# Lead-in of a graph-and-Mamba kernel: the folded bias on VectorE and TensorE, the support copies on ScalarE

## What was changed

The two PSUM reads of each support tile (`read_support`) move from VectorE's program to ScalarE's, as activations with Copy. In VectorE's program `read_support(q)` stood behind `apply_tok(q + 2)`; in ScalarE's it stands behind `rstd_tok(q + 3)`. The folded bias was 64 one-column products, 4 for each of 16 columns. Now VectorE multiplies W_in's four blocks of 128 x 2048 by b_fc1 per partition and adds them up in `wsum`, which lies in the buffer `du`, and TensorE makes 16 one-column products of it with a column of ones. SyncE's program is not touched.

```diff
+        wsum = du[:, :, :].rearrange("p e t -> p (e t)")
...
+            def read_support(q, t, stored):        # on ScalarE
+                act.wait_ge(s_mm, q + 1)
+                if stored is not None:
+                    act.wait_ge(s_stored[t], stored)
+                for b in range(2):
+                    src = s_bank[t][b]
+                    act.activation(sout[t].rearrange("p a f -> p (a f)")[:, b * 512:b * 512 + 512],
+                                   src[:, :], ACT.Copy).then_inc(s_out, 1)
...
-            with act.Fori(1, n_grp // 2 - 1) as j:
+            with act.Fori(2, n_grp // 2 - 1) as j:
                 rstd_tok(j * 2 + 1, 1)
+                read_support(j * 2 - 2, 0, j * 16 - 16)
                 read_transposed(j * 2, 0, j * 2 - 1)
                 rstd_tok(j * 2 + 2, 0)
+                read_support(j * 2 - 1, 1, j * 16 - 16)
                 read_transposed(j * 2 + 1, 1, j * 2)
...
             with dve.Fori(2, n_grp // 2 - 1) as j:
                 stats_tok(j * 2 + 1, 1, j * 16 + 16)
                 apply_tok(j * 2 + 1, 1)
-                read_support(j * 2 - 1, 1, j * 16 - 16)
                 stats_tok(j * 2 + 2, 0, j * 16 + 32)
                 apply_tok(j * 2 + 2, 0)
-                read_support(j * 2, 0, j * 16)
...
+            dve.wait_ge(w_big, SP_BIG)
+            for k in range(DMT):
+                by = cols[:, C_B1 + k:C_B1 + k + 1]
+                if k == 0:
+                    dve.tensor_scalar(wsum, win[:, k, :], by, None, ALU.mult).then_inc(bias_sum, 1)
+                else:
+                    dve.wait_ge(bias_sum, k)
+                    dve.scalar_tensor_tensor(wsum, win[:, k, :], by, wsum, ALU.mult, ALU.add).then_inc(bias_sum, 1)
...
+                    pe.wait_ge(bias_sum, DMT)
                     for e in range(2 * E):
-                        for k in range(DMT):
-                            ins = pe.matmul(dst[:, e:e + 1], win[:, k, e * P:(e + 1) * P],
-                                            cols[:, C_B1 + k:C_B1 + k + 1], start=(k == 0), stop=(k == DMT - 1))
+                        ins = pe.matmul(dst[:, e:e + 1], wsum[:, e * P:(e + 1) * P], one[:, :], start=True, stop=True)
```

More of the change, by code:

```diff
@@ L275, in graph_mamba_program @@
         s_stored = [sem("s_stored0"), sem("s_stored1")]
+        bias_sum = sem("bias_sum")
         fold_mm = sem("fold_mm")
@@ L569, in _ @@
             read_transposed(1, 1, None)
-            with act.Fori(1, n_grp // 2 - 1) as j:
+            rstd_tok(3, 1)
+            read_support(0, 0, None)
+            read_transposed(2, 0, 1)
+            rstd_tok(4, 0)
+            read_support(1, 1, None)
+            read_transposed(3, 1, 2)
+            with act.Fori(2, n_grp // 2 - 1) as j:
                 rstd_tok(j * 2 + 1, 1)
+                read_support(j * 2 - 2, 0, j * 16 - 16)
                 read_transposed(j * 2, 0, j * 2 - 1)
                 rstd_tok(j * 2 + 2, 0)
+                read_support(j * 2 - 1, 1, j * 16 - 16)
                 read_transposed(j * 2 + 1, 1, j * 2)
             rstd_tok(n_grp - 1, 1)
+            read_support(n_grp - 4, 0, 8 * (n_grp - 4))
             read_transposed(n_grp - 2, 0, n_grp - 3)
+            read_support(n_grp - 3, 1, 8 * (n_grp - 4))
             read_transposed(n_grp - 1, 1, n_grp - 2)
+            read_support(n_grp - 2, 0, 8 * (n_grp - 2))
+            read_support(n_grp - 1, 1, 8 * (n_grp - 2))
             for n in range(FOLDS):
@@ L799, in apply_tok @@
                                       ALU.subtract, ALU.mult).then_inc(s_xn, 1)
[L801 to L808, removed]
             stats_tok(0, 0, 16)
@@ L816, in _ @@
             apply_tok(2, 0)
-            read_support(0, 0, None)
             stats_tok(3, 1, 32)
             apply_tok(3, 1)
-            read_support(1, 1, None)
             stats_tok(4, 0, 48)
             apply_tok(4, 0)
-            read_support(2, 0, 16)
             with dve.Fori(2, n_grp // 2 - 1) as j:
@@ L826, in _ @@
                 apply_tok(j * 2 + 1, 1)
-                read_support(j * 2 - 1, 1, j * 16 - 16)
                 stats_tok(j * 2 + 2, 0, j * 16 + 32)
                 apply_tok(j * 2 + 2, 0)
-                read_support(j * 2, 0, j * 16)
             stats_tok(n_grp - 1, 1, n_grp // 2 * 16)
             apply_tok(n_grp - 1, 1)
-            read_support(n_grp - 3, 1, 8 * (n_grp - 4))
-            read_support(n_grp - 2, 0, 8 * (n_grp - 2))
-            read_support(n_grp - 1, 1, 8 * (n_grp - 2))
             dve.wait_ge(w_small, SP_SMALL)
             dve.wait_ge(st_zero, 2)
+            dve.wait_ge(w_big, SP_BIG)
[6 more added lines that the diff above has]
+                    dve.scalar_tensor_tensor(wsum, win[:, k, :], by, wsum, ALU.mult, ALU.add).then_inc(bias_sum, 1)
             def read_gnn(s, h):
```

## The computation

```python
x = x + adj @ (layernorm(x) @ gnn_weight) + gnn_bias        # x 8192x256, adj 8192x8192
h = layernorm(x) @ W_fc1.T + b_fc1                          # 8192x512
u, z = split(h @ W_in.T)                                    # 8192x1024 each
u = silu(causal_conv4(u) + conv_b)
dt, B, C = split(u @ W_xproj.T); delta = softplus(dt @ W_dt.T + b_dt)
y = selective_scan(u, delta, A, B, C) + u * D               # 16 states per channel
x = x + ((y * silu(z)) @ W_out.T) @ W_fc2.T + b_fc2
```

## The kernel as it stood

| what | value |
|---|---|
| time, median of 3 | 4654.78 us (4651.02 to 4660.83) |
| time of the profiled execution | 4652.19 us |
| its span in the trace | 4650.4 us |
| PE, DVE, ACT, POOL busy, share of the span | 92%, 89%, 75%, 82% |
| 60 to 90 us: PE, DVE, ACT busy in each 10 us | 9.23 to 9.26, 8.71, 2.95 us |
| granted clock of PE, 130 to 146 us | 1.00 |
| the same, 146 to 150 us | 0.64 |
| the same, 150 to 160 us | 0.50 |
| the same, 160 to 180 us | 0.72 |
| the same, 180 to 220 us | 1.00 |

### Profiler output for the unedited kernel

One profiled execution on the slowest core, in us unless ns is written; L12 is line 12 of the kernel. 1 busy time (PEld: TensorE's weight loads), 2 busy tenths in 40 slices (PEclk: granted clock), 3 DMA queues, 4 the chain that ended last, 5 costly groups with the idle time before them and its releaser, 6 DMA issues.

```text
span 4650.4 us, 86685 instructions
## 1 busy us (share of the span) xinstructions
PE 4296.5 (92%) x22400; PEld 3631.6 (78%) x22400; DVE 4128.6 (89%) x5136; ACT 3493.5 (75%) x9388; POOL 3822.2 (82%) x3211
## 2 busy tenths in 40 slices
PE   7999999999999999999999999999999999999974
PEld 6878888787878878787887878788787878878753
DVE  6039999999999999999999989999999999999999
ACT  2058877777887777788777878878787887878785
POOL 1048889888888988888898888889888888888887
PEclk9899999999999999999999999999999999999976
DMA  6443343344333334433333444333344333334300
GB/s 237 156 157 127 122 132 119 115 150 140 125 119 132 119 119 150 138 127 119 129 119 122 150 131 131 122 119 123 129 150 129 129 122 122 125 129 150 98 1 5
DMA packets 311109, 585.93 MB, mean 126 GB/s; under 512 B 34736, under 2 KB 34992, under 8 KB 309968
## 3 DMA queue, kind: packets, MB, share of 16 engines
q1 hardware_dynamic: 310480, 578.99, 38.1%
HBM read 562.08 MB, written 16.78 MB: 124 GB/s over the span
## 4 chain that ended last, share of the span: by engine, by line
PE 41%; POOL 19%; issue 17%; DVE 14%; ACT 8%; DVEq 1%; DMA 0%; POOLq 0%; ACTq 0%; SPq 0%
POOL bx L459 14%; PE g L1074 13%; PE m L1175 9%; PE m L1202 9%; DVE hx L860 8%; PE y L1094 5%; DVE pr L869 3%; POOL pr L474 2%; ACT bc L738 2%; ACT hx L605 2%; PE m L1224 1%; PE m L1127 1%; POOL delta L495 1%; PE m L1119 1%; POOL bx L466 1%
## 5 line engine op out<-in xcount | busy, mean ns | idle before, releaser
L860 DVE TENSOR_TENSOR_SCAN hx<-hx,bx 128x512 f32<-128x512 f32 x2048 | 2494.8, 1218 | 184.2 <-ACT hx L605 171.4
L459 POOL TENSOR_TENSOR bx<-du,bc 128x1024 f32<-128x1024 f32 x1024 | 2435.3, 2378 | 81.5 <-DVE hx L860 65.0
L1074 PE MATMUL g<-adj_sb,sup_sb 128*128 128x256 f32 x8192 | 1972.3, 386 | 1.4 <-DVE x1n L849 1.1
L605 ACT ACTIVATE hx<-delta,a_neg 128x256 f32<-128x256 f32 x4096 | 1789.7, 469 | 66.2
L1074 PEld LDWEIGHTS g<-adj_sb,sup_sb 128*128 128x128 f32 x8192 | 1526.8, 194 | 211.7 <-issue 21.2
L869 DVE TENSOR_TENSOR pr<-hx,bc 128x512 f32<-128x512 f32 x2048 | 1378.1, 673 | 74.9 <-PE y L1094 74.9
L1094 PE MATMUL y<-ident,pr 128*128 128x128 f32 x5632 | 778.9, 282 | 128.0 <-POOL pr L474 74.5
L1094 PEld LDWEIGHTS y<-ident,pr 128*128 128x128 f32 x5632 | 682.0, 145 | 234.6 <-POOL pr L474 99.4
L474 POOL TENSOR_TENSOR pr<-pr 128x512 f32<-128x512 f32 x640 | 815.6, 1274 | 11.6 <-DVE pr L869 10.9
L601 ACT ACTIVATE state<-hx 128x2 f32<-128x2 f32 x2044 | 339.7, 166 | 580.6 <-DVE pr L869 559.4
L1175 PE MATMUL m<-uraw,taps 128*128 128x256 f32 x2048 | 466.9, 380 | 41.3 <-ACT u L647 41.3
(11 more groups left out here) (96 smaller groups left out, 3187.2 us busy)
## 6 DMA issues: line engine op xcount, KB each, us to landing
adj_sb<-adj_g SPq DMA_DIRECT2D x1024, 256.0 KB, 2.8
sup_sb<-support SPq DMA_DIRECT2D x1024, 256.0 KB, 3.3
delta<-x_tok SPq DMA_DIRECT2D x16, 512.0 KB, 3.8
support<-ysb SPq DMA_DIRECT2D x16, 512.0 KB, 2.9
xin<-x_fm SPq DMA_DIRECT2D x32, 256.0 KB, 2.6
out<-ob SPq DMA_DIRECT2D x32, 256.0 KB, 2.0
bc<-w_in_t SPq DMA_DIRECT2D x2, 2048.0 KB, 11.0
bx<-w_out SPq DMA_DIRECT2D x2, 1024.0 KB, 9.4
```

The costliest lines, as they stand in the source:

```text
L459: pool.tensor_tensor(bx[:, k:k + 2, :].rearrange("p s (a t) -> p (s a) t", a=2), v, bc[:, 0, np_:np_ + 2, :].rearrange("p s (a t) -> p (s ...
L605: ins = act.activation(hx_bank[i % HX_RING][:, a * T:(a + 1) * T], delta[:, d, :], ACT.Exp, scale=a_neg[:, n:n + 1])
L860: dve.tensor_tensor_scan(hx, hx, bx[:, i % BX_RING, :], 0.0, ALU.mult, ALU.add).then_inc(scan_done, 1)
L1074: ins = pe.matmul(g_bank[:, f * T:(f + 1) * T], sup_sb[:, r % RING, kt % KL * F + f * P:kt % KL * F + (f + 1) * P], adj_sb[:, r % RING, kt ...
```

## Timing with the edit

About level: a run takes 0.22% more time than it did.

| what | before | after |
|---|---|---|
| median of 22 runs each | 4650.22 us | 4660.55 us |
| ratio, 95% interval | | 1.0022 [1.0016, 1.0027] |
| time of the profiled execution | 4652.19 us | 4658.08 us |
| its span in the trace | 4650.4 us | 4656.3 us |
| folds begin on TensorE | 101.47 us | 131.45 us |

The kernel is 10.3 us slower by the medians, and 5.9 in the span of the profiled executions. The folds begin 29.98 us later, the bias fold is 19.68 us shorter, and the first graph product, on which everything else waits, is read 10.58 us later.

A forecast was written before the change was run, and what follows sets the result against it. The lead-in, in series ahead of everything else, was to decide, its support stage paced by a closed loop of 7.8 us a tile. 33 us lost and 21 saved made 12 slower: 4667 us, range 4652 to 4684.

The forecast's parts named there:

- the two large terms: Lead-in: 31 us more from the support stage's closed loop, and 19 us saved in the bias fold.
- two small terms: Lead-in: 2 to 3 us saved in the first graph product, 2 us lost to TensorE's lower clock in the support stage.
- The main cause of the loss: Support stage: a closed loop puts one load's whole way in each tile, 7.8 us against 4.92, 31 us more.
- The bias fold: TensorE in the lead-in: from 23.30 to 4.5 us with a quarter of the records, saving 19 us.
- The lead-in reaches the end in full: The lead-in runs in series ahead of everything else, so its 33 us lost and 21 saved reach the end.
- The step that failed: Graph product behind the bias fold: 58.30 us to about 55.5 without the low clock, 2 to 3 us saved.
- The term of 2 us for a lower clock in the support stage: Support stage: TensorE, under 60% busy, may lose clock, for 2 us more.
- The way to the other side: Support stage: loads landing in 2.6 us make turns 6.8, loss about 20, time 4654 us; within 0.2% 0.27, faster 0.10.

## Afterwards

### Why the prediction was right

The prediction was 4667 us, slower, in a range of 4652 to 4684. Measured were 4660.55 us, 10.3 above the kernel before, where 12 had been worked out. Of the 6.4 us between forecast and measurement 4.6 are the kernel before itself, whose median of 3 runs was 4654.78 us and of 22 runs 4650.22. The mechanism and the two large terms are what the runs show; two small terms were wrong, and that they cancelled is luck. It was close as well: "slower by over 0.2%" had got 0.63 and "within 0.2%" 0.27, and the ratio of 1.0022 [1.0016, 1.0027] lies on the line between the two.

**The main cause of the loss** is a closed loop in the stage that makes the support in 16 tiles, and the move of the reads made it. In ScalarE's program the read of support tile q stands behind the deviation of tile q+3; the deviation waits for load q+3; SyncE issues load q+4 only behind the store of tile q, and the store waits for the read. So one load's whole way lies in each tile. The prediction said 7.8 us to a tile where it had been 4.92; the trace after shows 7.82. Over the stage it said 31 us more, and TensorE's folds of the weights behind it begin 30.0 us later.

That it is the loop and not the cost of the reads on ScalarE, two runs show, each with the same instructions in another order. With the read ahead of the deviation a tile took 5.0 us and the kernel 0.9948 of the time before. With SyncE's load ahead of the store the stage was bound by TensorE at 4.33 us and the kernel took 0.9944. With the reads moved alone and the old bias fold the kernel took 1.0071 of the time before.

VectorE did get free, as meant, but TensorE had been as full, busy 9.25 us in 10 where VectorE was busy 8.71. With the loop open the folds began at 102.35 and 99.00 us, against 101.47 before, so that in the profiles the move was worth 2.5 us at best. By the medians these two kernels are 3.7 and 6.2 us below the one with the bias part alone, which is inside the intervals.

**The bias fold** was to go from 23.30 to about 4.5 us, 19 saved. It went to 3.49 us, 19.7 saved, and with this part alone the kernel took 0.9949 of the time before. VectorE's sums were to lie under the other folds; they ended 40 us before they were needed.

**The lead-in reaches the end in full**, as the prediction's first step has it, within what these runs can tell. VectorE first reads a graph product 10.6 us later than before with the whole change, 31.6 later with the reads alone and 15.4 earlier with the bias part alone; the medians moved by 10.3, 32.6 and -20.0 us. From that read to the end of the span the six profiles show 4421 to 4430 us, so a difference of a few microseconds between two of these kernels is not told by one profile.

**The step that failed** is the term that gave the first graph product 2 to 3 us back. Before, the product begins behind the bias fold at half clock, and the prediction put it at about 55.5 us without that. It takes 58.79 us where it took 58.51. The clock falls in the kernel after too, at the end of the short bias fold, and again the product runs at half clock early on. Busy time by stretch, with the granted clock third from the end of each line, first of the kernel before, whose product begins at 165.92 us:

```profile
164.00:168.00 4.00, 4.00 (x15) 3.64 (x16) 0.00 (x0) 0.18 (x1) 0.00 (x0) 0.50 0.00 0
168.00:172.00 4.00, 4.00 (x13) 3.24 (x13) 0.00 (x0) 0.00 (x0) 0.00 (x0) 0.62 0.32 83
```

Then of the kernel after, whose product begins at 176.22 us:

```profile
174.00:176.00 2.00, 2.00 (x21) 2.00 (x20) 0.00 (x0) 0.00 (x0) 0.00 (x0) 1.00 0.00 0
176.00:178.00 2.00, 2.00 (x10) 1.68 (x10) 0.00 (x0) 0.18 (x1) 0.00 (x0) 0.70 0.00 0
178.00:180.00 2.00, 2.00 (x6) 1.62 (x5) 0.00 (x0) 0.00 (x0) 0.00 (x0) 0.50 0.00 0
180.00:182.00 2.00, 2.00 (x10) 1.72 (x9) 0.00 (x0) 0.00 (x0) 0.00 (x0) 0.94 0.74 248
```

With each stretch taken as a mix of the two levels, 1.00 and 0.50, these clocks give an estimate of 5.1 us of the product at half clock before and 3.4 after, which wins about 0.8 us and not 2 to 3. The product loses as much to its support loads, for which TensorE's matmuls wait 0.39 and 0.47 us; before, from 180 to 220 us, TensorE was busy without a gap. Why these loads come later than they are wanted is open. With the bias part alone the product had no such gap and still took 58.85 us, with the clock at 0.50 from 150 to 156 us.

The term of 2 us for a lower clock in the support stage was hardly needed either. The clock did fall, to 0.78 to 0.88, and TensorE was busy 69% of 60 to 90 us where under 60% had been reckoned. But in six of the seven turns of the loop from 68 to 123 us the chain of waits does not run through TensorE; the one in which it does took 7.98 us where the others took 7.74 to 7.84. The two errors, 2 to 3 us too hopeful and about 2 us too gloomy, cancelled.

**The way to the other side** was a load that lands in 2.6 us with less traffic beside it. The traffic did thin out, to a DMA share of 0.29 from 80 to 90 us where it had been 0.57, and the loads still took 3.5 us in the median (3.6 before). A store is issued 0.55 to 0.92 us ahead of each of the loads from 69 us on; that it holds the load up is not shown. In the kernel with the load issued ahead of its store the last store lies 1.6 to 2.2 us back, and the median is 3.4 us; and in the kernel after the two loads from 14.9 to 19 us, which no store precedes, took 3.1 and 3.3 us. No load from 8 us on took under 3.1 us there.

### What to carry to other kernels

When an operation moves to another engine, price its place in that engine's program before its duration: every instruction behind which it now stands becomes something it waits for, and with a transfer queue that issues loads and stores in one order this can close a loop through a load. Write the loop down as a chain (what releases what, how many tiles it spans) and divide its length by the tiles. Here the loop was 7.8 us long over one tile, against the 4.9 us that a tile had taken, and swapping two lines of ScalarE's program gave back about 30 us.

The Trainium skill, Perfetto Trace Analysis, "Optimizing Scalar/DVE Operations", says that with VectorE saturated it may make sense to hand some of its work to ScalarE. Here the work itself cost less there, 0.59 us on ScalarE for a read of 128x512 out of PSUM that took 0.68 on VectorE, and yet the kernel took 1.0071 of its time with the reads moved behind the deviation: the place in the program decided. The Trainium skill, Perfetto Trace Analysis, "Optimization Strategy", has the reader find the gaps of an engine, and for each the semaphore that it waits for and the instruction that updates it. In this trace that question finds the loop: VectorE's gap of 4.09 us ahead of the statistics at 80.53 us ends with the load.

### What the hardware showed beside

VectorE's multiplication of 128x2048 float32 by a column took 1.28 us, and the same with an addition of a second tensor 2.35 us, all of them in SBUF. The Trainium skill, VectorE: DVE Perf Modes, "The perf-mode tier table", has for 2048 float32 elements in SBUF 1227 ns for `tensor_scalar` and 2293 for `tensor_tensor`. The trace agrees within 5%, if the operation with the addition, which has no row there, is set beside `tensor_tensor`.

TensorE's clock fell in or just behind the one-column products of the bias fold, through which its record shows it busy without a gap, and in all six kernels the graph product behind them ran at 0.50 early on. In the kernel after, the clock was 1.00 up to 176 us and then 0.70 and 0.50 in the next two stretches of 2 us; the products had ended at 176.2. With the bias part alone it was 0.82 from 148 to 150 us, while the last of these products ran, and 0.50 from 150 to 156; the fold took 3.95 us there and not 3.49. So a shorter bias fold did not spare the graph product the low clock.
